# Straight-line code for a graph-attention pass, two whole-array row matmuls per round, and a bf16 penalty tile

**Trace summary.** The page is one execution under the profiler, slowest core; times in us unless marked ns, Lnnn a source line. Parts: engine busy times, 40 slices in busy tenths (PEclk is TensorE's granted clock), DMA queues, the critical chain, the costliest instruction groups (busy, mean ns, idle before and its releaser), DMA issues. The chain is left out here.

```text
span 5825.5 us, 179655 instructions
## 1 busy us (share of the span) xinstructions
PE 5756.7 (99%) x66463; PEld 2146.2 (37%) x66463; DVE 5614.4 (96%) x8689; ACT 5417.3 (93%) x6408; POOL 5451.5 (94%) x1183
## 2 busy tenths in 40 slices
PE   7999999999999999999999999999999999999998
PEld 6433333333333333333333333333333333333333
DVE  5899999999999999999999999999999999999998
ACT  4799999999999999999999999999999999999998
POOL 4699999999999999999999999999999999999997
PEclk9999999999999999999999999999999999999999
DMA  5322222222222222222222222222222222222222
GB/s 175 90 76 74 79 81 73 77 79 76 84 71 78 82 72 85 73 82 78 72 84 77 79 77 76 78 78 78 76 86 70 76 85 71 84 77 70 86 73 61
DMA packets 337364, 465.92 MB, mean 80 GB/s; under 512 B 30848, under 2 KB 204032, under 8 KB 337152
## 3 DMA queue, kind: packets, MB, share of 16 engines
q1 hardware_dynamic: 337152, 463.03, 27.2%
HBM read 436.22 MB, written 26.74 MB: 79 GB/s over the span
## 5 line engine op out<-in xcount | busy, mean ns | idle before, releaser
L896 DVE SCALAR_TENSOR_TENSOR ps<-bank,table,work 128x512 f32<-128x512 f32 x8192 | 5490.4, 743 | 104.9 <-PE bank L1147 37.0
L607 ACT ACTIVATE ps<-ps,shift 128x1024 f32<-128x1024 f32 x4096 | 4428.8, 1145 | 292.3 <-DVE ps L896 291.5
L1147 PE MATMUL bank<-drow,sel 128*32 128x512 bf16 x32768 | 2584.4, 381 | 20.4 <-DVE ps L896 15.7
L483 POOL TENSOR_TENSOR work<-ps 128x2048 f32<-128x2048 f32 (+1 forms) x512 | 2355.3, 4600 | 217.5 <-ACT ps L607 198.1
L1159 PE MATMUL bank<-ps,table 128*32 128x512 f32 x16384 | 2144.0, 592 | 0.0
L435 POOL TENSOR_SCALAR pen<-raw 128x2048 f32<-128x2048 f32 x257 | 1822.3, 7090 | 24.8 <-issue 3.2
L1147 PEld LDWEIGHTS bank<-drow,sel 128*32 128x32 bf16 x32768 | 823.3, 96 | 2352.1 <-DVE ps L896 1388.6
L439 POOL TENSOR_TENSOR raw<-raw,pen 128x2048 f32<-128x2048 f32 x257 | 1185.1, 4611 | 0.0
L1164 PE MATMUL bank<-ps,unit_col 128*8 128x512 f32 x8320 | 1136.9, 592 | 0.2 <-PEq L1297 0.2
L1134 PE MATMUL bank<-eye,raw 128*128 128x128 f32 x4100 | 673.2, 287 | 0.0
L1159 PEld LDWEIGHTS bank<-ps,table 128*32 128x32 f32 x16384 | 500.8, 110 | 366.2 <-issue 20.4
(11 more groups left out here) (118 smaller groups left out, 506.4 us busy)
## 6 DMA issues: line engine op xcount, KB each, us to landing
raw<-in_adj_dram SPq DMA_DIRECT2D x257, 1024.0 KB, 5.3
table<-table_dram SPq DMA_DIRECT2D x512, 272.0 KB
ps<-in_x_dram SPq DMA_DIRECT2D x8, 1024.0 KB, 11.9
table_dram<-resid SPq DMA_DIRECT2D x64, 128.0 KB, 1.8
resid_dram<-result SPq DMA_DIRECT2D x64, 128.0 KB, 1.8
sel<-col_dram SPq DMA_DIRECT2D x512, 12.0 KB
resid<-resid_dram SPq DMA_DIRECT2D x16, 512.0 KB, 5.5
out_dram<-result SPq DMA_DIRECT2D x16, 512.0 KB, 4.3
```

The source lines that it names most:

```text
L483: gp.tensor_tensor(dsum[:, s % 2, lo - 4:hi - 4, :], ps[:, lo:hi, 2 * v, :], ps[:, lo:hi, 2 * v + 1, :], ALU.add).then_inc(paired, 2)
L607: nc.scalar.activation(two, two, ACT.Exp, bias=shift[:, h:h + 1], scale=scales[h]).then_inc(p_ready, 1)
L896: v.scalar_tensor_tensor(ps[:, PLACE[h], 2 * v_half + at % 2, :], V[at % 4][:, :], table[:, at // 2, at % 2, C + h:C + h + 1], tbl[:, at % ...
L1147: ins = mm(V[at % 4][cols, :], sel[:, at // 2, at % 2, h, cols], drow[:, half, :], start=False, stop=False, skip_group_check=True)
```

**Timings so far.**

| what | value |
|---|---|
| time, median of 3 | 5828.86 us |
| profiled execution, its time / its span | 5827.3 us / 5825.5 us |
| instructions | 179655 |
| PE busy / DVE busy | 5756.7 us (99%) / 5614.4 us (96%) |
| ACT busy / POOL busy | 5417.3 us (93%) / 5451.5 us (94%) |
| VectorE scores (L896) | x8192, mean 743 ns, 5490.4 us busy |
| VectorE idle before scores | 104.9 us, of it 37.0 us put down to TensorE's rows |
| row matmuls (L1147) | x32768, mean 381 ns |
| transposes of adj (L1134) | x4100, mean 287 ns |
| GpSimd pair sums (L483) / masks (L439) | mean 4600 ns / 4611 ns |
| queues that carry instructions | 2.31 MB and 0.58 MB |
| mean granted clock of TensorE | 0.996 |

**Reference program.**

```python
h = maximum(layernorm(x), 0)
hh = (h @ W.T).reshape(n, H, D)
s_src, s_dst = einsum('nhd,hd->nh', hh, a_src), einsum('nhd,hd->nh', hh, a_dst)
attn = s_src[:, None, :] + s_dst[None, :, :] + adj[:, :, None] * We[:, 0] + be
attn = where(adj > 0, attn, -inf)
attn = softmax(leaky_relu(attn, 0.2), axis=1)
out = x + einsum('ijh,jhd->ihd', attn, hh).reshape(n, H * D) + h @ Wr.T + br
```

**Patch.** In the first pass the loops over octets become Python loops on all five engines, so that all octets are written out as instructions. Two of the eight rows of a round, the one issued ahead of the transposes and the one behind them, become one matmul over all 128 columns of the array, in place of four over 32 columns. The tile `pen` becomes bf16.

```diff
-        pen = sb("pen", [P, NI, QUAD])
+        pen = sb("pen", [P, NI, QUAD], BF16)
...
-                with sp.Fori(0, OCTS - 1) as o:
+                for o in range(OCTS - 1):
...
-                with gp.Fori(2, OCTS - final) as o:
+                for o in range(2, OCTS - final):
...
-                with act.Fori(1, OCTS) as o:
+                for o in range(1, OCTS):
...
-                with dve.Fori(1, OCTS) as o:
+                for o in range(1, OCTS):
...
+            def add_row_whole(at, h, half):
+
+                mm(V[at % 4][:, :], sel[:, at // 2, at % 2, h, :], drow[:, half, :],
+                   start=False, stop=False, skip_group_check=True).then_inc(v_ready, 1)
...
-                add_row(i, 0, half)
+                add_row_whole(i, 0, half)
                 if not begin:
                     pe.wait_ge(e_ready, r * 8 - 2)
                 prepare(r + 1, (i + 1) % 8)
...
                 if of_one is not None:
-                    next_row(r - 1, 6, i - 1, 3, of_one)
+                    pe.wait_ge(e_ready, r * 8 - 1)
+                    add_row_whole((i - 1) % 8, 3, of_one)
...
-                with pe.Fori(1, OCTS) as o:
+                for o in range(1, OCTS):
```

**Outcome.** The edit saved 0.56% of the run time.

The changed kernel takes 5795.24 us (median of 4 runs, 5794.7 to 5797.38) against 5828.31 us of the kernel before: 33 us less, a ratio of 0.9944 with a 95% interval of 0.9927 to 0.9961. The profiled execution has a span of 5795.6 us.

What follows compares the result with a forecast made beforehand. TensorE was taken to pace the first pass, VectorE close behind. Saving 0.05 us per round over 1024 rounds, some 50 us, gave 5829 - 50 = 5779 us; predicted 5780 us, 8 in 10 between 5650 and 5845 us.

Steps and rivals of the forecast that it cites:

- TensorE's stream paces the rounds: First pass: TensorE's matmuls start without a hole and set the pace; VectorE, at 5.43 us per round, is close behind.
- The prediction's term: Rows beside the transposes: whole-array rows on both sides save 0.05 us per round, some 50 us over 1024 rounds.
- part of a turn goes away: Around the transposes: turns cost about 0.1 us going in, perhaps as much back; beside the sums only part stays.
- code without loops brings nothing: First pass: writing out the loops gains nothing by itself, as 464 scores pass six loop ends without a visible stall.
- it costs nothing: First pass: straight-line code should cost nothing, since each first octet already is straight-line, though more instructions must be fetched.
- The way to end slower: GpSimd's penalty: bf16 output slows its 7.09 us by 1.2 us, adding 100 us, to 5930 us; slower overall given 0.18.
- GpSimd would hold gains at 5.22 us per round: GpSimd's penalty, mask and two pair sums take 20.9 us per four rounds, limiting any gain unless bf16 makes it quicker.
- the floor of some 5.2 us: VectorE's scores: following TensorE at 0.645 us each between transposes, its own floor is some 5.2 us per round.

**Why the prediction was right, and where its step was off.**

**What bounds.** The prediction said that TensorE's stream paces the rounds, with VectorE close behind. That held. With one row in the middle of the round as the only whole-array matmul, between narrower ones, TensorE's stream grew by about 0.2 us per round, and the kernel by 219 us over 1024 rounds. The gain agrees: with the row ahead of the transposes alone, TensorE's stream got shorter by some 0.04 us per round, 41 us in all, and the kernel by 43 us. VectorE's idle time, in contrast, says nothing here: it was 104.9 us before, 105.5 us after a gain of 33 us, and 61.8 us with the rows alone, which is about as quick as the full change.

**The main cause.** The 33 us come from one line, the row ahead of the transposes. Alone it took the kernel from 5828.04 to 5784.8 us. As a whole-array matmul it lets the weights of the first transpose load while the row streams, 0.21 us ahead of the transpose, where before they loaded only behind the turn of the array (its change between 32 and 128 columns). From the first transpose to the next row there were 0.58 us before, 0.53 with the row ahead alone, 0.49 with the row behind alone and 0.44 with both. So the row ahead takes off 0.05 us with or without the other, and the row behind 0.09; the 0.09 us come back behind that row, the 0.05 don't. The round gets some 0.04 us shorter (from the row before the changed one to the sums 1.31 us, before 1.35), and 1024 x 0.04 us is 41 of the 43 us. An estimate from the loads' mean durations fits: 141 ns for a transpose and 97 for the whole-array row, so that 0.044 us less would stand in the open in each round, 45 us in all. That the 0.05 us are the load is read from these traces; no run changed the load alone.

**The term that was off.** The prediction's term was 0.05 us per round for whole-array rows on both sides, on the ground that the turns then lie beside the sums and part of them stays: 50 us, and 5779 us. Measured were 0.03 us per round and 5795.24 us. The step that failed is that part of a turn goes away. It stays whole: 0.10 us on the way in and 0.09 to 0.10 on the way out, at the three places where it was measured (beside the transposes, behind a whole-array row next to them, and in the middle of the round). What was saved is the load of weights behind it. That a gain of about this size came all the same was luck: the prediction named a saving that isn't there and did not name the one that is. And the second row, behind the transposes, which the sum counted as a gain, saves nothing: the 0.09 us gained ahead of that row come back behind it, and alone it made the kernel 8 us slower (5835.83 us). Those 8 us fit the sums of every second round, which follow that row directly and then take 0.88 us in place of 0.86. Both rows together took more time than the first one alone (5792.27 against 5784.8 us, loops kept).

The Trainium skill, "TensorEngine Tiling (Array Packing)", section Tiling Modes, states that changing the tiling mode drains TensorE. The traces agree: 0.10 us between the end of a stream of 32-column matmuls and the first weight load for 128 columns. The Trainium skill, "TensorE: Matmul & The Clock Gate", section The mechanism, says that a weight load overlaps matmuls in flight only when its row group differs, though its opening paragraph also allows a load into a background weight buffer. The trace with the row ahead agrees with that paragraph and not with the word "only": there the loads of the transposes, on 128 rows, start 0.01 us behind the start of a matmul on 128 rows, and the measurement decides.

**Loops.** That code without loops brings nothing held. That it costs nothing held only within the interval: with loops written out and the bf16 tile, but the old rows, the kernel took 5832.21 us against 5828.04, ratio 1.0007 (0.9997 to 1.0017), while one instruction queue moved 8.57 MB in place of 2.31. Each of those runs lies above each run of the kernel before, and with the new rows in both the full change took 5795.24 us against 5792.27 with loops and the float32 tile. So 3 to 4 us seem to be given back. Which of the two parts does it is open, as they were tried only together.

**GpSimd.** The way to end slower, a bf16 output that slows the penalty, did not happen: 7087 ns against 7090. The mask became quicker instead (4122 ns against 4611), and that is off the path. The forecast that GpSimd would hold gains at 5.22 us per round was not put to the test, since the quickest kernel still took 5.39 us (10.78 for two rounds); the same goes for the floor of some 5.2 us that it gave VectorE.

**What to carry to other kernels.**

Where TensorE changes between narrow and whole-array matmuls and its stream has no holes, count the turns. In this kernel each cost about 0.10 us wherever it was put, so moving one was no gain, and a whole-array matmul among narrow ones paid two (0.214 us per round). What could be gained was the first thing behind the turn: a matmul that loads little and streams long (97 ns of load, 0.22 us to the next start) hid the larger load behind it (141 ns). Try each side of such a pair alone; here the better half was held back by the other.

**What the runs showed that was not expected.**

The two mirror-image rows had effects of opposite sign, -43 us and +8 us, though each puts a whole-array row next to the same transposes. A sum over an operand in bf16 and one in float32 on GpSimd took 11% less than with both in float32 (4122 against 4611 ns), while a bf16 output of the penalty made no difference. And the trace of the changed kernel lacks half of the whole-array row matmuls, the same one in every round in the stretches read here, which alone lowers TensorE's busy share from 99 to 96%; the kernel with the rows alone has them all and is as quick.
